# A Mamba-2 and feed-forward layer on one core: decay copies, low halves, normalisations and down roundings moved to other places

**Profiler page.** The page is one execution under the profiler, slowest core; times in us unless marked ns, Lnnn a source line. Parts: engine busy times, 40 slices in busy tenths (PEclk is TensorE's granted clock), DMA queues, the critical chain, the costliest instruction groups (busy, mean ns, idle before and its releaser), DMA issues. The chain is left out here.

```text
span 1129.6 us, 15546 instructions
## 1 busy us (share of the span) xinstructions
PE 1044.2 (92%) x5074; PEld 860.2 (76%) x5074; DVE 736.9 (65%) x1401; ACT 500.8 (44%) x913; POOL 631.4 (56%) x601
## 2 busy tenths in 40 slices
PE   5789999988739999999999999999999999999995
PEld 4678877877528888878878887887888778888884
DVE  6778877778764554587366656764666685666645
ACT  4578777776622333443223334522334442333420
POOL 6323433445633777664687766648776636876500
PEclk9899999999969999999999999999999999999998
DMA  5200111111202333673623338644334734333723
GB/s 187 95 28 29 58 56 46 48 48 65 75 10 71 107 110 110 215 261 102 208 75 112 112 121 279 225 128 161 112 112 154 276 122 167 112 112 124 267 94 121
DMA packets 68039, 138.84 MB, mean 123 GB/s; under 512 B 7680, under 2 KB 14080, under 8 KB 67840
## 3 DMA queue, kind: packets, MB, share of 16 engines
q1 hardware_dynamic: 67968, 137.95, 36.1%
HBM read 99.12 MB, written 38.80 MB: 122 GB/s over the span
## 5 line engine op out<-in xcount | busy, mean ns | idle before, releaser
L1649 POOL TENSOR_TENSOR slot_lo<-slot_raw,slot_hi 128x448 fp32r<-128x448 f32 x200 | 230.7, 1187 | 135.1 <-ACT slot_hi L991 135.1
L744 PE MATMUL bank<-hf_hi,slot_hi 128*128 128x512 f32 x700 | 273.9, 391 | 13.3 <-DVE hf_lo L1388 10.0
L744 PE MATMUL bank<-hf_hi,slot_lo 128*128 128x512 f32 x700 | 272.9, 390 | 0.0
L744 PE MATMUL bank<-hf_lo,slot_hi 128*128 128x512 f32 x700 | 272.9, 390 | 0.0
L744 PEld LDWEIGHTS bank<-hf_hi,slot_hi 128*128 128x128 f32 x700 | 131.8, 188 | 43.2 <-issue 10.3
L807 PE MATMUL bank<-dn_hi,a_hi 128*128 128x512 f32 x400 | 158.2, 395 | 4.3 <-DVE a_lo L1395 4.2
L808 PE MATMUL bank<-dn_lo,a_hi 128*128 128x512 f32 x400 | 156.3, 391 | 0.0
L809 PE MATMUL bank<-dn_hi,a_lo 128*128 128x512 f32 x400 | 156.2, 390 | 0.0
L1395 DVE TENSOR_TENSOR a_lo<-araw,a_hi 128x512 fp32r<-128x512 f32 x100 | 103.3, 1042 | 81.0 <-ACT a_hi L1043 80.8
L744 PEld LDWEIGHTS bank<-hf_lo,slot_hi 128*128 128x128 f32 x700 | 131.8, 188 | 27.2
L744 PEld LDWEIGHTS bank<-hf_hi,slot_lo 128*128 128x128 f32 x700 | 131.7, 188 | 27.3
(11 more groups left out here) (160 smaller groups left out, 1931.0 us busy)
## 6 DMA issues: line engine op xcount, KB each, us to landing
act_scratch<-prod SPq DMA_DIRECT2D x50, 512.0 KB, 2.9
araw<-act_scratch SPq DMA_DIRECT2D x100, 256.0 KB, 3.2
slot_raw<-in_w_gu SPq DMA_DIRECT2D x50, 384.0 KB, 3.8
dn_raw<-in_w_dn SPq DMA_DIRECT2D x50, 256.0 KB, 4.8
a<-in_w_gu SPq DMA_DIRECT2D x50, 128.0 KB, 3.2
xin<-in_x SPq DMA_DIRECT2D x16, 256.0 KB, 2.9
xres<-in_x SPq DMA_DIRECT2D x16, 256.0 KB, 2.6
h_scratch<-h1b SPq DMA_DIRECT2D x16, 256.0 KB, 2.0
```

Of the source, the lines that this page charges most:

```text
L744: mm = nc.tensor.matmul(psum[:], w[slot][:, wb, k, :], h[:, xb, k, :], start=start and k == 0 and i == 0, stop=k == 1 and i == 2, skip_gro ...
L1649: G.tensor_tensor(lo[:, part], w[:, part], hi[:, part].bitcast(F32), ALU.subtract).then_inc(wt_lo, 1)
```

**Old kernel.**

- median of 3 runs: 1130.88 us (1129.74 to 1131.4)
- the profiled execution: 1131.3 us, span 1129.6 us
- TensorE matmuls busy: 1044.2 us, 92%
- VectorE, ScalarE, GpSimd busy: 736.9, 500.8, 631.4 us
- TensorE granted clock, 308 to 336 us: 0.68
- TensorE waits for the decay copies (at_lo), 40 to 290 us: 18.2 us in 9 waits
- TensorE waits for normalised tokens (xf), whole span: 14.2 us in 5 waits
- TensorE waits for low halves of tokens (hf_lo): 10.0 us, 1 wait

**Task.**

```python
h = rmsnorm(hidden_states, ln1_w)
h = res + mamba2(h, ...)          # chunks of 128 tokens, 4 heads
h2 = rmsnorm(h, ln2_w)
mlp = silu(h2 @ gate_w.T) * (h2 @ up_w.T) @ down_w.T
x = layernorm(x + (h + mlp))
y = (silu(x @ W_gate.T) * (x @ W_up.T)) @ W_down.T
out = layernorm(x + y)
```

**Change tried.** On ScalarE the copies that build the decay matrices of the next tile's first chunk move from the end of a slot to ahead of the last two convolution SiLUs. On VectorE the low halves of the turned tokens move from the end of a tile's last slot to the next slot, behind the state update and the skip. In the phases the first pair of tokens of phase 1 is loaded and normalised inside phase 0's units, the next pairs' normalisation moves, one more activation is rounded inside a phase's last unit, roundings of down weights move from that unit to the first down step, and GpSimd makes the low half of the second next weight block near the end of the second sweep instead of at its beginning.

```diff
@@ sync
-                    if f == F - 2 and ph < NPH - 1:
+                    if f == (F - 2 if ph else F - 4) and ph < NPH - 1:
                         load_pair(ph + 1, 0)
                         load_pair(ph + 1, 1)
@@ scalar: projection
                     evacuate(i, 9)
+                    decay_inputs(i, 0, parity(i))
                     conv_silu(i, 4)
                     conv_silu(i, 5)
@@ scalar: mixer_slot
                     if c < CPT - 1:
                         decay_inputs(i, c + 1, parity(i))
-                    else:
-                        decay_inputs(i.next(), 0, 1 - parity(i))
                     load_exp_table(i.of(CPT, c + 1))
@@ scalar: unit
                 if u == F - 1:
-                    for n in range(2):
+                    for n in range(3):
                         high_of_act(ph, n)
...
-                if u >= F - 3:
-                    for f in range(F):
-                        if units_before(ph, f) == u - (F - 4):
-                            high_of_down(ph, f)
+                if F - 3 <= u < F - 1:
+                    highs_of_down(ph, u - (F - 4))
+
+            def highs_of_down(ph, freed):
+
+                for f in range(FS[ph]):
+                    if units_before(ph, f) == freed:
+                        high_of_down(ph, f)
@@ scalar: down_step
-                if n + 2 < 2 * F:
+                if 0 < n < 2 * F - 2:
                     high_of_act(ph, n + 2)
+                if s == 0 and f == 0:
+                    highs_of_down(ph, 3)
@@ scalar: start
             projection(Tile(0), 0, lambda: sum_squares(Tile(1)))
+            act.wait_ge(consts_ready, 5)
             projection(Tile(0), 1)
-            act.wait_ge(consts_ready, 5)
-            decay_inputs(Tile(0), 0, 0)
@@ vector: mixer_slot
                     add_skip(prev, pc, pb)
+                if c == 0 and lows:
+                    low_of_norm(i.next())
                 if c == 0:
                     weigh(i, c)
...
                     add_residual(prev, pc)
-                if c == CPT - 1 and ahead:
-                    low_of_norm(i.next(2))
@@ vector: down_step
-                        if normed(ph + 1) and f == pair_steps(ph)[j] - 2:
+                        if normed(ph + 1) and j and f == pair_steps(ph)[j] - 2 - (j == 1):
                             normalize_pair(ph + 1, j)
@@ vector: start
             halo(Tile(0))
-            low_of_norm(Tile(1))
@@ vector: units, meanwhile
+                        if ph == 0 and f == F - 2 and k == 0:
+                            normalize_pair(1, 0)
@@ gpsimd: down_step
-                for v in range(2):
-                    if s == 1 and f == 1:
-                        sums_of_weights(U0[ph] + F + v)
-                        low_of_weights(U0[ph] + F + v)
+                if s == 1 and f == 1:
+                    sums_of_weights(U0[ph] + F)
+                    low_of_weights(U0[ph] + F)
+                    sums_of_weights(U0[ph] + F + 1)
+                if s == 1 and f == F - 2:
+                    low_of_weights(U0[ph] + F + 1)
```

More of the change, by code:

```diff
@@ L1316, in weigh, with mixer_slot @@
                                 ALU.mult).then_inc(att_ready, 1)
-            def mixer_slot(i, c, b, first=False, ahead=True, meanwhile=lambda: None):
+            def mixer_slot(i, c, b, first=False, ahead=True, lows=True, meanwhile=lambda: None):
                 prev, pc, pb = (i, c - 1, b) if c else (i.next(-1), CPT - 1, 1 - b)
```

**Effect.** The edit hardly moved the run time (+0.27%).

With the change the kernel took 1133.48 us (median of 11 runs, 1129.94 to 1134.58), beside 1130.41 us without it (11 runs, 1127.92 to 1132.08). The ratio is 1.0027, with a 95% interval of 1.0017 to 1.0037: slower by about 3 us, where 1123.9 us had been predicted.

A forecast was written before the change was run, and what follows sets the result against it. TensorE, busy 92% of the span, was taken to bound the kernel by matrix work plus gaps. From 1130.9 us, 10 us won in the phases and 3 us lost in the mixer gave 1123.9 us, range 1118.5 to 1129.0.

The forecast's parts named there:

- the 10 us to be won in the feed-forward phases: From 350 us on, three kinds of TensorE wait (tokens, activations' low halves, new unit's sums) shrink or go: together about 10 us.
- The mixer's sum: Mixer, first and last tile: delayed work at both ends costs about 0.8 and 2.4 us, entered as 3 us lost.
- frees VectorE at a place where TensorE and ScalarE pace it: Mixer: VectorE's earlier state update frees it where the other two engines set the pace; little expected, no size given.
- The decay copies: Mixer: ScalarE's copies now precede the weight rounding, costing about 2.4 us at the last tile, 0.8 us at the first.
- The tokens' term: Between the first two phases: normalising earlier removes a 2.5 us wait and an estimated 1.2 us of six slow matmuls.
- The low halves of the activations: Where sweeps begin: a third high half made inside the last unit wins 3 of 4.2 us of waits.
- GpSimd's step: First unit of a new phase: doubling the residual before making the low halves removes 3.4 us of waits for sums.

**Why the prediction was wrong.**

**The step that failed** is the 10 us to be won in the feed-forward phases. The prediction added up 3.7 us for the normalised tokens, 3 us for the low halves of the activations and 3.4 us for the sums of a new phase's unit, and set 3 us lost in the mixer against them. In the profiled executions the phases took 790.4 us instead of 791.0, so 0.6 us was won in place of 10, and the mixer took 3.5 us more. Of the three gains only the last was there. The mixer's sum came near, but it left out two effects in the tiles that nearly cancel, and one of them is the largest loss of the whole change.

**The main cause of the measured outcome** is the new place of the low halves of the turned tokens, behind the state update and the skip. With this one thing put back the kernel took 1129.40 us instead of 1133.48, less than the kernel before. TensorE's projection of the next tile waits for these low halves. In five of the tiles it started 1.74 to 1.78 us after the scores' last product began, and 0.58 to 0.76 us with them put back. The prediction said of this move that it frees VectorE at a place where TensorE and ScalarE pace it, and gave it no price. In the kernel before VectorE idles for 3.15 us ahead of the low halves, which looks like room for the state update and the skip, 2.2 us. It isn't: the state update needs TensorE's last product of the slot, and after the change VectorE waited for that until 182.75 us. So the low halves began at 184.82 and ended at 186.10 us, with TensorE idle for the last 0.76 us of that. The profile places 2.3 us of the 4.1 us in the mixer. The rest of the difference lies in stages that the move can't reach and is not explained. The low halves were not moved without the decay copies, so what this move costs in the old order is open.

**The decay copies** were to cost 0.8 us at the first tile and 2.4 us at the last, and nothing in between. With the change TensorE waits 2.0 us for the first tile's last SiLU where it had waited 1.5 us for the copies, the stretch up to the first tile's decay product is 1.0 us longer (it scatters from 44.4 to 46.2 us), and the one behind the last tile's is 2.9 us longer. Both ends came about as read. What the prediction missed is the tiles between. With the low halves put back and the copies in their new place these take 242.0 us instead of 244.7: the copies win some 2.7 us there, and the low halves of the turned tokens take 2.3 us of it back (1.1 to 2.4 us by the three kernels that have both moves). That the mixer's sum came out near 3 us is luck. Over the whole kernel the copies' place makes no difference that the times can tell: 1129.40 us, beside 1129.21 us with the copies put back too. Between the two profiles the phases begin 1.9 us later with the copies in their new place.

**The tokens' term failed in sign.** The prediction took away the 2.5 us that TensorE waited for normalised tokens between the first two phases, with 1.2 us of matmuls at half clock behind it. With the token parts alone added to the kernel before it took 1133.39 us, 2 to 3 us more than without them (ratio 1.0019). The wait was real and went, but it had given the load of the fifth slice of activations, which the fifth step of a sweep needs, time to land. Without it TensorE came sooner to steps whose rounding hung on that load, and three waits of together 3.9 us stood where two of 2.5 us had stood, with matmuls at half clock again (0.63 instead of 0.39 us each; 6 before, 6 with the token parts alone, 12 with the whole change). That the late load is the cause of two of them is shown: with it issued ahead of four down weights in the changed kernel the two waits went, and the kernel took 1128.76 us. The third, 2.64 us, is VectorE held up while GpSimd subtracts: a subtraction of 0.7 us took 3.39 us beside one of 3.29 us, and with the order turned round the tokens' normalisation took 4.04 instead of 1.41 us and TensorE waited the same 2.64 us for it. The hold is not new: in the kernel before two such subtractions took 4.34 us together beside one of GpSimd's of 3.10 us, and TensorE did not wait there.

A page agrees with this: the Trainium skill, in "SBUF — State Buffer", section "SBUF: two separate sides", says that a VectorE instruction with two inputs in SBUF and a GpSimd instruction that reads SBUF share a pair of ports, and that whichever starts first keeps it to its end while the other is blocked. Both inputs of this subtraction and of this normalisation are in SBUF, and they end within 0.6 us of the end of GpSimd's (500.83 and 500.28 us, 498.57 and 498.02 us).

**The low halves of the activations** were to win 3 of 4.2 us by a third high half made early. The waits rose to 7.5 us in all, of which 3.2 us stand in the first sweep of phase 0 and belong to the waits just told. In phase 1 the wait of 1.68 us at the third step went, and 1.29 and 0.66 us appeared at the fifth and a later one. They hang on the same load: with it issued first both went, and the sweeps of phase 1 took 80.24 us instead of 82.51. The third high half was not run by itself.

**GpSimd's step held.** The two waits of 1.68 us for the unit's sums went, the units of phases 1 and 2 became 1.93 and 2.00 us shorter, and with this part alone the kernel took 1128.01 us, a ratio of 0.9970, some 3 us. It was put at 3.4 us.

So the account is, by the times of the runs: about -3 us from GpSimd's order, +2 to 3 us from the tokens, +4 to 5 us from the low halves of the turned tokens (2.3 us by the profile), and about nothing from the decay copies. What is left for the activations' rounding, by subtraction, is about -1 us. That is within what these runs can tell, and it takes the parts to be independent, which the shared load makes doubtful. The sum of 10 us was built from waits as if each could be taken out alone. Two kinds of them hung on one load that came next; behind the third, whose price held, VectorE next waits for TensorE's own last product.

**What to carry to other kernels.**

Before a wait is counted as a gain, ask what is the next thing that the waiting engine needs, and whether it would have come in time had the wait not been there: relate its arrival to the start of the stage, not to the present wait. Work that another engine waits for goes ahead of work that itself has to wait; an idle hole in front of it is only room if what is put there can start when the hole begins. And a load that everything behind it hangs on belongs ahead of loads that are needed later.

**What the runs showed of the hardware.**

The price of a gap in TensorE's work differs by run. A wait of 1.68 us for a_lo in phase 1 was followed by no matmul at half clock in the kernel before, and one of 1.76 us at the same place, with GpSimd's reordering alone, by 8 of them (0.63 instead of 0.39 us each). The sweeps of phase 0 with the wait of 2.64 us had 6 to 13 of them, in six kernels.

A load of 256 KB that was issued behind four others of that size landed 5.2 us after its issue in the kernel after, and 4.2 us after it when it was issued ahead of them. The median of all 100 loads of slices in the kernel after is 2.7 us. The Trainium skill, in "DMA: Bandwidth & Descriptors", section "Queues, rings and completion order", says that each DMA engine takes the descriptors of a ring in their order; the 1.0 us between the two agrees with that. The larger part of what the move won is its earlier issue: 3.6 us behind the first down matmul instead of 5.9.
